# Masking the last query tile's diagonal scores by a TensorE product instead of a select on GpSimd, with new order lists

## The diff under test

For the last tile alone, the select on GpSimd is dropped. A table `mask_t` (0 on and under the diagonal of each head, -1e30 elsewhere) is built on GpSimd near the start, with one memset and one affine_select. Each of the four diagonal units of the last tile then gets a first product, the identity times the table, into the same bank, and the scores' product is added to it. `V.3.0` waits on the exponentials instead of on the selects. The other twelve selects stay. All four order lists are new.

```diff
+        mask_t = sb("mask_t", [P, NG, P], BF16)
...
+            def late_keys():
+
+                pool.first(g.memset(mask_t[:].bitcast(F32), 0.0)).then_inc(pads, 1)
+                pool.wait_ge(pads, 3)
+                pool.first(g.affine_select(out=mask_t[:], in_=mask_t[:], compare_op=ALU.is_ge, fill=NEG, base=0,
+                                pattern=[[0, NG], [1, P]], channel_multiplier=-1)).then_inc(late_rdy, 1)
...
-                pe.first(mm(ps_s[:, s % SCORE_BANKS, :], Ks[:, half, kk, cols(j)], Qs[:, kk, :, cols(i)], start=True, stop=True)).then_inc(sc_mm, 1)
+                masked = GROUPS[n][0] == NT - 1 and j == i
+                if masked:
+
+                    pe.wait_ge(late_rdy, 1)
+                    pe.first(mm(ps_s[:, s % SCORE_BANKS, :], ident_bf[:], mask_t[:], start=True, stop=False))
+                pe.first(mm(ps_s[:, s % SCORE_BANKS, :], Ks[:, half, kk, cols(j)], Qs[:, kk, :, cols(i)], start=not masked, stop=True)).then_inc(sc_mm, 1)
...
-                if j == i:
+                if j == i and t < NT - 1:
                     pe.wait_ge(causal, 4 * (t + 1))
                 else:
                     pe.wait_ge(exp_done, UNITS.index((2 * t + 1, j, 1)) + 1)
```

The order lists, where the prediction speaks of them (the first lines of TensorE's list, then its stretch around the last tile, the same stretch of ScalarE's, and parts of GpSimd's):

```diff
-idle.0.2 idle.0.7 xt.B q.B xt.A r.B k q.A r.A idle.0.3 v idle.0.6 K.0 pr.B.0 pr.B.1 idle.0.2 K.1 M.0.0 M.0.1 idle.0.1 M.0.2
+idle.0.2 idle.0.7 idle.0.3 xt.B r.B q.B xt.A k q.A r.A v idle.0.6 K.0 pr.B.0 pr.B.1 K.1 idle.0.2 M.0.0 M.0.1 idle.0.1 M.0.2
...
-S.3.1.1 S.4.1.0 S.4.1.1 T.5 V.1.0 T.6 V.1.1 S.4.0.0 oT.0 S.4.0.1 M.7.1 S.5.1.0 S.5.1.1 onT.0 V.1.2 S.5.0.0 y.0 S.5.0.1 S.6.0.0
-oT.1 S.6.0.1 T.7 V.2.0 onT.1 S.7.0.0 x2.0 V.2.1 y.1 S.7.0.1 idle.3.2 oT.2 idle.3.7 idle.3.3 onT.2 x2.1 V.3.0 y.2 U.0.0 G.0.0
+S.3.1.1 M.6.1 M.7.0 S.4.1.0 S.4.1.1 M.7.1 S.4.0.0 S.4.0.1 V.1.0 T.6 V.1.1 V.1.2 S.5.1.0 oT.0 S.5.1.1 oT.1 S.5.0.0 onT.0 S.5.0.1
+S.6.0.0 onT.1 y.0 S.6.0.1 y.1 T.7 V.2.0 V.2.1 x2.0 S.7.0.0 S.7.0.1 idle.3.2 oT.2 idle.3.7 idle.3.3 x2.1 onT.2 V.3.0 y.2 U.0.0
...
-E.6.0.0 mT.7 E.6.0.1 E.7.0.0 onT.1 x2.0 oc.2 E.7.0.1 x2.1 onT.2 oc.3 RU.0.0 RG.0.0 RU.1.0 RU.2.0 RG.1.0 onT.3 x2.2 RG.2.0 lexp.0
+E.5.0.1 E.6.0.0 E.6.0.1 mT.7 oc.2 x2.0 E.7.0.0 E.7.0.1 x2.1 onT.2 oc.3 RU.0.0 RU.1.0 RG.0.0 RG.1.0 RU.2.0 onT.3 x2.2 RG.2.0
...
-pw.B pw.A ones sel.0.0.0 sel.0.0.1 sel.0.1.0 root sel.0.1.1 hi.0 sel.1.0.0 hi.1 bl sel.1.0.1 sel.1.1.0 hi.2 hi.3 sel.1.1.1
-sel.2.0.0 hi.4 sel.2.0.1 sel.2.1.0 pad rs.0 sel.2.1.1 sel.3.0.0 sel.3.0.1 sel.3.1.0 rs.1 sel.3.1.1 x2l.0 x2l.1 hi.5 rs.2 x2l.2
+pw.B pw.A late ones sel.0.0.0 sel.0.0.1 sel.0.1.0 root sel.0.1.1 sel.1.0.0 sel.1.0.1 bl hi.0 sel.1.1.0 hi.1 hi.2 sel.1.1.1
+sel.2.0.0 sel.2.0.1 pad hi.3 sel.2.1.0 sel.2.1.1 hi.4 rs.0 rs.1 x2l.0 x2l.1 hi.5 rs.2 x2l.2 rs.3 MN.0 MN.1 MN.2 MN.3 hi.6 MN.4
```

More of the change, by code:

```diff
@@ L63 @@
 TENSOR_ORDER = """
-idle.0.2 idle.0.7 xt.B q.B xt.A r.B k q.A r.A idle.0.3 v idle.0.6 K.0 pr.B.0 pr.B.1 idle.0.2 K.1 M.0.0 M.0.1 idle.0.1 M.0.2
-pr.B.2 pr.B.3 pr.B.4 M.0.3 pr.B.5 M.0.4 pr.B.6 M.0.5 M.0.6 pr.B.7 pr.A.0 pr.A.1 M.0.7 pr.A.2 M.1.0 pr.A.3 pr.A.4 M.1.1 pr.A.5
-M.1.2 T.0 M.1.3 pr.A.6 M.1.4 pr.A.7 M.1.5 M.1.6 S.0.3.0 S.0.3.1 M.1.7 S.0.0.0 M.2.0 S.0.0.1 M.2.1 S.0.1.0 M.2.2 S.0.1.1 M.2.3
-T.1 S.0.2.0 M.2.4 S.0.2.1 M.2.5 gr.0 M.2.6 S.1.3.0 M.2.7 gr.1 S.1.3.1 M.3.0 M.3.1 S.1.0.0 S.1.0.1 gr.2 gr.3 M.3.2 M.3.3 S.1.1.0
@@ L68 @@
-S.1.1.1 M.3.4 M.3.5 flip V.0.0 spread V.0.1 T.2 M.3.6 S.1.2.0 M.3.7 S.1.2.1 M.4.0 S.2.2.0 M.4.1 S.2.2.1 S.2.0.0 M.4.2 M.4.3
-S.2.0.1 S.2.1.0 T.3 V.0.2 V.0.3 T.4 S.2.1.1 M.5.0 M.5.1 S.3.2.0 M.5.2 S.3.2.1 S.3.0.0 M.5.3 S.3.0.1 M.6.0 S.3.1.0 M.6.1 M.7.0
-S.3.1.1 S.4.1.0 S.4.1.1 T.5 V.1.0 T.6 V.1.1 S.4.0.0 oT.0 S.4.0.1 M.7.1 S.5.1.0 S.5.1.1 onT.0 V.1.2 S.5.0.0 y.0 S.5.0.1 S.6.0.0
-oT.1 S.6.0.1 T.7 V.2.0 onT.1 S.7.0.0 x2.0 V.2.1 y.1 S.7.0.1 idle.3.2 oT.2 idle.3.7 idle.3.3 onT.2 x2.1 V.3.0 y.2 U.0.0 G.0.0
@@ new lines @@
+pr.B.2 pr.B.3 pr.B.4 M.0.3 pr.B.5 M.0.4 pr.B.6 pr.B.7 M.0.5 M.0.6 pr.A.0 pr.A.1 M.0.7 M.1.0 pr.A.2 pr.A.3 M.1.1 pr.A.4 pr.A.5
+M.1.2 T.0 M.1.3 M.1.4 pr.A.6 pr.A.7 M.1.5 M.1.6 S.0.3.0 M.1.7 S.0.3.1 M.2.0 S.0.0.0 M.2.1 S.0.0.1 S.0.1.0 M.2.2 T.1 S.0.1.1
+M.2.3 S.0.2.0 M.2.4 gr.0 gr.1 S.0.2.1 M.2.5 M.2.6 S.1.3.0 S.1.3.1 M.2.7 M.3.0 S.1.0.0 gr.2 M.3.1 M.3.2 gr.3 S.1.0.1 M.3.3
+S.1.1.0 M.3.4 S.1.1.1 M.3.5 S.1.2.0 M.3.6 flip V.0.0 spread M.3.7 M.4.0 S.1.2.1 T.2 V.0.1 T.3 M.4.1 M.4.2 S.2.2.0 S.2.2.1 M.4.3
@@ new lines @@
+M.5.0 S.2.0.0 S.2.0.1 M.5.1 S.2.1.0 V.0.2 T.4 S.2.1.1 S.3.2.0 M.5.2 S.3.2.1 M.5.3 S.3.0.0 M.6.0 S.3.0.1 S.3.1.0 V.0.3 T.5
+S.3.1.1 M.6.1 M.7.0 S.4.1.0 S.4.1.1 M.7.1 S.4.0.0 S.4.0.1 V.1.0 T.6 V.1.1 V.1.2 S.5.1.0 oT.0 S.5.1.1 oT.1 S.5.0.0 onT.0 S.5.0.1
+S.6.0.0 onT.1 y.0 S.6.0.1 y.1 T.7 V.2.0 V.2.1 x2.0 S.7.0.0 S.7.0.1 idle.3.2 oT.2 idle.3.7 idle.3.3 x2.1 onT.2 V.3.0 y.2 U.0.0
+U.1.0 G.0.0 oT.3 G.1.0 lg.0 U.2.0 G.2.0 onT.3 x2.2 G.3.0 y.3 U.3.0 idle.4.5 G.0.1 G.1.1 lg.2 U.0.1 U.1.1 lg.1 x2.3 U.2.1 U.3.1
@@ L76 @@
+G.2.1 lg.3 idle.4.2 U.0.2 G.3.1 U.1.2 U.2.2 G.0.2 idle.4.4 G.1.2 U.3.2 rT.1 rT.0 bi.0 bi.1 G.2.2 U.4 rT.2 U.5 rT.3 G.3.2 bi.2
+bi.3 D.0 G.4 G.5 D.1 U.6 D.2 G.6 U.7 G.7 D.3 D.4 G.8 U.8 G.9 D.5 U.9 D.6 U.10 G.10 D.7 G.11 U.11 G.12 D.8 U.12 D.9 G.13 D.10
+U.13 G.14 D.11 U.14 D.12 U.15 G.15 D.13 D.14 D.15
 """.split()
 SCALAR_ORDER = """
-xc.B xc.A k0 q0.B k1 q1.B vv Kl.0 q0.A pr.B.0 pr.B.1 Kl.1 pr.B.2 pr.B.3 q1.A pr.B.4 pr.B.5 pr.B.6 pr.B.7 pr.A.0 pr.A.1 pr.A.2
-pr.A.3 pr.A.4 pr.A.5 mT.0 pr.A.6 pr.A.7 E.0.3.0 E.0.3.1 E.0.0.0 E.0.0.1 E.0.1.0 mT.1 E.0.1.1 E.0.2.0 E.0.2.1 E.1.3.0 E.1.3.1
@@ L81 @@
-E.1.0.0 E.1.0.1 E.1.1.0 E.1.1.1 mT.2 E.1.2.0 E.1.2.1 E.2.2.0 E.2.2.1 E.2.0.0 mT.3 E.2.0.1 E.2.1.0 mT.4 E.2.1.1 E.3.2.0 E.3.2.1
-E.3.0.0 E.3.0.1 E.3.1.0 oc.0 E.3.1.1 mT.5 E.4.1.0 mT.6 E.4.1.1 E.4.0.0 E.4.0.1 E.5.1.0 onT.0 E.5.1.1 oc.1 E.5.0.0 E.5.0.1
-E.6.0.0 mT.7 E.6.0.1 E.7.0.0 onT.1 x2.0 oc.2 E.7.0.1 x2.1 onT.2 oc.3 RU.0.0 RG.0.0 RU.1.0 RU.2.0 RG.1.0 onT.3 x2.2 RG.2.0 lexp.0
-RG.3.0 RU.3.0 RG.0.1 RU.0.1 RG.1.1 RU.1.1 x2.3 RU.2.1 RU.3.1 RG.2.1 RU.0.2 RG.3.1 RU.1.2 lexp.1 RG.0.2 RU.2.2 RU.3.2 lexp.2
@@ L85 @@
-RG.1.2 RG.2.2 lexp.3 rT.0 rT.1 GL.0 rT.2 rT.3 GL.1 RG.3.2 GL.2 RG.4 GL.3 RU.4 GL.4 RG.5 RU.5 RG.6 GL.5 RU.6 RG.7 RU.7 GL.6 RU.8
-RG.8 GL.7 GL.8 RG.9 RU.9 GL.9 RG.10 RU.10 RU.11 GL.10 RG.11 GL.11 RG.12 GL.12 RU.12 RU.13 RG.13 RU.14 GL.13 RG.14 GL.14 RU.15
-RG.15 GL.15
+xc.B xc.A k0 q0.B k1 q1.B vv Kl.0 q0.A pr.B.0 pr.B.1 Kl.1 pr.B.2 pr.B.3 pr.B.4 q1.A pr.B.5 pr.B.6 pr.B.7 pr.A.0 pr.A.1 pr.A.2
+pr.A.3 pr.A.4 pr.A.5 mT.0 pr.A.6 pr.A.7 E.0.3.0 E.0.3.1 E.0.0.0 E.0.0.1 mT.1 E.0.1.0 E.0.1.1 E.0.2.0 E.0.2.1 E.1.3.0 E.1.3.1
@@ new lines @@
+E.1.0.0 E.1.0.1 E.1.1.0 E.1.1.1 E.1.2.0 mT.2 E.1.2.1 E.2.2.0 E.2.2.1 mT.3 E.2.0.0 E.2.0.1 E.2.1.0 E.2.1.1 E.3.2.0 E.3.2.1
+E.3.0.0 mT.4 E.3.0.1 E.3.1.0 oc.0 E.3.1.1 E.4.1.0 E.4.1.1 mT.5 mT.6 E.4.0.0 E.4.0.1 oc.1 E.5.1.0 E.5.1.1 onT.0 E.5.0.0 onT.1
+E.5.0.1 E.6.0.0 E.6.0.1 mT.7 oc.2 x2.0 E.7.0.0 E.7.0.1 x2.1 onT.2 oc.3 RU.0.0 RU.1.0 RG.0.0 RG.1.0 RU.2.0 onT.3 x2.2 RG.2.0
+RG.3.0 lexp.0 RU.3.0 RG.0.1 RG.1.1 RU.0.1 RU.1.1 x2.3 RU.2.1 lexp.1 RU.3.1 RG.2.1 RU.0.2 RU.1.2 lexp.2 RG.3.1 RU.2.2 RG.0.2
+lexp.3 RU.3.2 rT.0 rT.1 GL.0 RG.1.2 rT.2 rT.3 GL.1 RG.2.2 RG.3.2 GL.2 RU.4 RG.4 RG.5 GL.3 RU.5 GL.4 RU.6 GL.5 RG.6 RG.7 RU.7
@@ L88 @@
+GL.6 RG.8 GL.7 GL.8 RU.8 RG.9 RU.9 GL.9 RG.10 RU.10 RG.11 RU.11 GL.10 RG.12 GL.11 RU.12 RG.13 GL.12 RU.13 GL.13 RG.14 RU.14
+GL.14 RU.15 RG.15 GL.15
 """.split()
 VECTOR_ORDER = """
-st.B av.B st.A av.A xn.B xn.A qc.B qs.B qa.B kc ka qc.A kl ql.B k2 qs.A q2.B qa.A Kh.0 ql.A Kh.1 M.0.0 M.0.1 M.0.2 M.0.3 q2.A
-M.0.4 M.0.5 M.0.6 M.0.7 M.1.0 cut.0 M.1.1 M.1.2 M.1.3 M.1.4 M.1.5 M.1.6 M.1.7 M.2.0 cut.1 M.2.1 M.2.2 M.2.3 M.2.4 M.2.5 M.2.6
-M.2.7 M.3.0 M.3.1 wm M.3.2 M.3.3 M.3.4 wtop M.3.5 cut.2 wsq M.3.6 M.3.7 wsc M.4.0 cut.3 M.4.1 M.4.2 M.4.3 cut.4 M.5.0 M.5.1
@@ L94 @@
-M.5.2 M.5.3 cut.5 M.6.0 M.6.1 cut.6 M.7.0 on.0 M.7.1 cut.7 lo.0 x1.0 on.1 x2n.0 lo.1 x1.1 on.2 x2n.1 lo.2 lo.3 lo.4 x1.2 on.3
-x2n.2 lg.0 x1.3 lo.5 x2n.3 lg.1 cs.0 x2l.3 cs.1 rt.0 lg.2 lg.3 rt.1 cs.2 cs.3 rt.2 bi.0 rt.3 bi.1 AC.0 bi.2 AC.1 bi.3 AC.2 AD.0
-AC.3 AD.1 AD.2 AC.4 AD.3 lo.6 AC.5 AD.4 AC.6 AD.5 AC.7 lo.7 AC.8 AD.6 AD.7 AC.9 AC.10 AD.8 AD.9 AC.11 AD.10 AC.12 AD.11 AC.13
+st.B av.B st.A xn.B av.A xn.A qc.B qs.B qa.B kc ka qc.A kl ql.B k2 qs.A q2.B qa.A Kh.0 ql.A Kh.1 M.0.0 M.0.1 M.0.2 M.0.3 q2.A
@@ new lines @@
+M.0.4 M.0.5 M.0.6 M.0.7 M.1.0 cut.0 M.1.1 M.1.2 M.1.3 M.1.4 M.1.5 M.1.6 M.1.7 cut.1 M.2.0 M.2.1 M.2.2 M.2.3 M.2.4 M.2.5 M.2.6
+M.2.7 M.3.0 cut.2 M.3.1 M.3.2 M.3.3 wm M.3.4 wtop M.3.5 M.3.6 wsq M.3.7 cut.3 M.4.0 wsc M.4.1 M.4.2 M.4.3 cut.4 M.5.0 M.5.1
+M.5.2 M.5.3 cut.5 M.6.0 lo.0 M.6.1 cut.6 M.7.0 lo.1 M.7.1 cut.7 on.0 on.1 lo.2 x1.0 x2n.0 x1.1 x2n.1 on.2 lo.3 x1.2 on.3 x2n.2
+lg.0 cs.0 x1.3 rt.0 x2n.3 lg.1 lg.2 x2l.3 cs.1 rt.1 cs.2 lg.3 rt.2 cs.3 bi.0 bi.1 rt.3 AC.0 lo.4 bi.2 AC.1 bi.3 lo.5 AC.2 AD.0
@@ L97 @@
+AD.1 AC.3 AC.4 AD.2 AC.5 AD.3 AD.4 AC.6 lo.6 AC.7 lo.7 AD.5 AC.8 AD.6 AC.9 AD.7 AC.10 AD.8 AD.9 AC.11 AD.10 AC.12 AD.11 AC.13
 AD.12 AC.14 AD.13 AC.15 AD.14 AD.15
@@ L100 @@
 POOL_ORDER = """
```

(12 more changed lines are left out.)

## What the kernel has to compute

```python
x = x + attn(layernorm(x))      # 16 heads of 8, 4 key/value heads, rope, causal
x = x + ffn(layernorm(x))       # 16 experts, 4 chosen for each token

scores = jnp.einsum('bshd,bthd->bhst', q, k) * scale
causal = jnp.tril(jnp.ones((Sx, Sx), dtype=bool))
scores = jnp.where(causal[None, None, :, :], scores, -jnp.inf)
attn = jax.nn.softmax(scores, axis=-1)
out = jnp.einsum('bhst,bthd->bshd', attn, v).reshape(Bx, Sx, Dx)
```

## Baseline

| | |
|---|---|
| time, median of 3 | 111.5 us (111.45 to 111.61) |
| time of the profiled execution | 111.44 us |
| its span, slowest core (all cores) | 109.9 us (109.1 to 109.9) |
| granted TensorE clock, all cores | 0.991 to 1.0 |
| TensorE busy, matmul | 100.7 us (92%) |
| VectorE busy | 88.9 us (81%) |
| ScalarE busy | 80.5 us (73%) |
| GpSimd busy | 61.6 us (56%) |
| the 16 selects of L411 on GpSimd | 10.4 us |
| TensorE's share of the chain that ended last | 82% |

### One profiled run, no edit

The page is one execution under the profiler, slowest core; times in us unless marked ns, Lnnn a source line. Parts: engine busy times, 40 slices in busy tenths (PEclk is TensorE's granted clock), DMA queues, the critical chain, the costliest instruction groups (busy, mean ns, idle before and its releaser), DMA issues.

```text
span 109.9 us, 2296 instructions; the slowest of 8 cores (109.1 to 109.9 us)
## 1 busy us (share of the span) xinstructions
PE 100.7 (92%) x782; PEld 64.2 (58%) x782; DVE 88.9 (81%) x264; ACT 80.5 (73%) x165; POOL 61.6 (56%) x72
## 2 busy tenths in 40 slices
PE   4959989999999999999999998999999999999840
PEld 1425857864773556544444866746776685766730
DVE  0367999999968695938869877888999879999880
ACT  4011577678973789999992899998998998998700
POOL 6942000004020496998476923599499999978600
PEclk9999999999999999999999999999999999999999
DMA  1789998700000000000000000000000000000003
GB/s 48 82 255 322 368 286 267 303 21 3 6 0 0 0 0 6 0 3 0 0 0 0 6 0 0 3 0 6 0 0 0 0 0 6 3 0 3 0 0 96
DMA packets 2748, 5.74 MB, mean 52 GB/s; under 512 B 672, under 2 KB 2096, under 8 KB 2480
## 3 DMA queue, kind: packets, MB, share of 16 engines
q1 hardware_dynamic: 2736, 5.60, 17.4%
HBM read 5.33 MB, written 0.26 MB: 51 GB/s over the span
## 4 chain that ended last, share of the span: by engine, by line
PE 82%; DVE 5%; DMA 4%; ACT 3%; issue 2%; POOL 0%; SPq 0%; DVEq 0%; ACTq 0%
PE ps_s L636 19%; PE ps_o L568 9%; PE ps_s L554 8%; PE ps_m L689 7%; PE ps_m L528 5%; PE ps_s L507 4%; DMA X<-x 4%; PE ps_x L689 4%; PE ps_s L528 3%; PE ps_m L526 2%; PE ps_o L689 2%; PE ps_o L644 2%; PE ps_x L540 2%; PE ps_x L621 2%; PE ps_s L526 1%
## 5 line engine op out<-in xcount | busy, mean ns | idle before, releaser
L426 POOL TENSOR_SCALAR low<-low 128x512 f32<-128x512 f32 x16 | 26.9, 1679 | 7.0 <-ACT low L800 6.1
L756 ACT ACTIVATE probs<-ps_s 128x512 f32<-128x512 f32 x40 | 21.6, 601 | 1.6 <-PE ps_s L554 1.2
L411 POOL TENSOR_SCALAR_AFFINE_SELECT probs<-probs 128x512 f32<-128x512 f32 x16 | 10.4, 662 | 21.4 <-ACT probs L756 21.3
L636 PE MATMUL ps_s<-x2hl,gu_hi 128*128 128x512 f16 (+2 forms) x96 | 20.9, 308 | 0.5 <-ACT low L800 0.3
L939 DVE TENSOR_REDUCE negmax<-ps_m 128x1 f32<-128x512 f32 (+3 forms) x30 | 18.0, 634 | 2.9 <-PE ps_m L528 2.8
L791 ACT ACTIVATE glu<-ps_s,gate_b,w_neg 128x512 f32<-128x512 f32 (+2 forms) x24 | 15.1, 635 | 1.1 <-PE ps_s L636 1.0
L800 ACT ACTIVATE low<-ps_s,up_b,w_neg 128x512 f32<-128x512 f32 (+2 forms) x24 | 14.8, 636 | 0.7 <-PE ps_s L636 0.5
L636 PE MATMUL ps_s<-x2hl,gu_lo 128*128 128x512 f16 (+2 forms) x48 | 14.5, 308 | 0.0
L401 POOL TENSOR_SCALAR gu_hi<-gu_s,w_scale 128x512 f16<-128x512 f32 x8 | 12.9, 1620 | 1.8 <-DVE w_scale L924 1.6
L554 PE MATMUL ps_s<-Qs,Ks 128*128 128x512 bf16 x40 | 13.6, 380 | 0.0
L1019 DVE SCALAR_TENSOR_TENSOR acts<-low,glu 128x512 f32<-128x512 f32 x16 | 11.7, 733 | 1.5 <-POOL low L426 0.9
(11 more groups left out here) (174 smaller groups left out, 188.6 us busy)
## 6 DMA issues: line engine op xcount, KB each, us to landing
gu_s<-gate_up SPq DMA_DIRECT2D x1, 2048.0 KB, 15.3
dn_s<-down SPq DMA_DIRECT2D x1, 1024.0 KB, 15.6
selq_s<-sel_q SPq DMA_DIRECT2D x1, 768.0 KB, 8.6
con<-consts SPq DMA_DIRECT2D x1, 384.5 KB, 6.0
X<-x SPq DMA_DIRECT2D x2, 128.0 KB, 3.4
con_a<-consts_a SPq DMA_DIRECT2D x1, 256.0 KB, 6.8
out<-y_out SPq DMA_DIRECT2D x4, 64.0 KB, 1.6
selk_s<-sel_k SPq DMA_DIRECT2D x1, 192.0 KB, 6.7
```

The lines of the kernel that those rows point to most:

```text
L426: pool.first(g.tensor_scalar(low[:, e % RING], low[:, e % RING], 2 * LIMIT, None, ALU.min)).then_inc(clip_done, 1)
L636: last = pe.first(mm(bank[:, at], w[:, e, which, :], x2hl[:, xp, at], start=(k == 0), stop=(k == 2)))
L756: act.first(a.activation(probs[:, slot(t, j), kk, half, :], ps_s[:, s % SCORE_BANKS, :], ACT.Exp)).then_inc(exp_done, 1)
```

## On the chip

New time over old: 1.0088, so slower.

| | before | after |
|---|---|---|
| time, median of 3 | 111.5 us | 112.39 us (112.37 to 112.46) |
| ratio to before | | 1.0088, 95% interval 1.006 to 1.0116 |
| span of the slowest core | 109.9 us | 110.8 us |
| GpSimd busy | 61.6 us | 59.4 us |
| VectorE busy | 88.9 us | 90.8 us |

The change made the kernel 0.9 us slower. The first lines come from the page of after; the selects' group has shrunk from 16 to 12, as it should.

What follows compares the result with a forecast made beforehand. TensorE was taken to bound the kernel. The terms -0.1 (select), -1.0 (earlier y.1), -0.3 (head) and +0.45 (mask products) gave -0.95 us; with about 0.35 us lost again, 0.6 us remained: 110.9 us, range 110.0 to 111.9.

Steps and rivals of the forecast that it cites:

- the head gains 0.3 us, as its dummy products move to where TensorE waits anyway: Start of TensorE's list: three dummy products of 0.33 us on the chain move to where TensorE waits anyway; -0.3 us.
- an earlier projection of tile 1 (y.1) brings the transpose of its normalised inputs (x2.1) and the first expert product 1 us forward: End of attention: y.1 goes ahead of V.2's eight products (1.06 us), bringing x2.1 and the first expert product forward; -1.0 us.
- the four mask products cost 0.45 us on the path: Last tile's scores on TensorE: four products cost 0.87 us together, two fall into a wait; some +0.45 us on the path.
- the 0.1 us put down for the dropped select: Before V.3.0: the shorter wait without the last tile's selects is worth perhaps 0.1 us, since x2.1 holds TensorE anyway.
- the experts' part gives 0.35 us of the gain back: Experts' part: about 0.35 us of the gain is lost again, as ScalarE and VectorE are nearly as full as TensorE.
- The way named for the other side: Strongest slower case: mask products cost +0.87 us, dummies hold x2.1, head and select give only 0.4 us; about 112.0 us.

## Review

### Why the prediction was wrong

The prediction was 110.9 us, in a range of 110.0 to 111.9; the kernel took 112.39 us, 0.9 us more than before. Two steps failed, each by about 1 us: a gain of 0.3 us at the start, which was a loss of 0.65, and a gain of 1.0 us from an earlier projection, of which nothing was left.

**The main cause of the loss is the new start of TensorE's list.** The kernel before took 112.08 us with that start alone, 0.65 us more than without it, and the changed kernel took 111.78 us with the old start, 0.6 us less. The start costs in two ways. Three more dummy products stand ahead of the first transpose: on the cores that start slowly this transpose then began at 8.00 to 8.14 us in four profiled kernels that have them, and at 7.62 to 7.84 us in four that don't (the latest core of each). And the second transpose stands behind both first projections, so no product is left to run while ScalarE copies it, and TensorE waits 0.47 us; the way from the first transpose to the stacking of the keys grew from 5.68 to 5.96 us, though three dummy products fewer stand in it. Taking out the three dummies alone gave back 0.2 us (112.2 us), but in that profiled execution the nine left took 0.25 us longer than the same nine before the change, so how the loss divides between dummies and transpose isn't settled.

**Point: the head gains 0.3 us, as its dummy products move to where TensorE waits anyway.** This step failed by 0.95 us. It rested on the slowest core alone, core 0 of before, where TensorE indeed stood idle from 6.45 to 7.46 us, waiting for tokens. On core 6 of before there was no such hole: the nine dummies ended at 7.74 us and the normalised tokens were there at 6.16. With the dummies added the cores of this kind became the slowest. The move of the second transpose wasn't weighed at all. Instead of -0.3 the head was worth +0.65 us.

**Point: an earlier projection of tile 1 (y.1) brings the transpose of its normalised inputs (x2.1) and the first expert product 1 us forward.** The projection was earlier, by 1.24 us counted from the first transpose on core 6 (the new list puts it ahead of all sixteen products of tile 2 with the values; the prediction counted eight; ScalarE's copy for it, onT.1, stands two jobs ahead of E.6.0.0 in the new list), but its gain ended in three waits one behind the other. First, VectorE's list has the residual of tile 1 behind the normalising of tile 0, which waited 1.07 us for a small operation of GpSimd that stood behind a weight scaling of 1.99 us. These are rows of after, core 6:

```profile
54.38 1.99 POOL L409 TENSOR_SCALAR gu_hi<-gu_s,w_scale 128x512 f16<-128x512 f32 x1
...
56.35 0.57 POOL L424 TENSOR_TENSOR rstd<-veps,mhalf 128x1 f32<-128x1 f32 x1
...
56.96 0.35 DVE L985 TENSOR_SCALAR x2n<-x,mv,rstd 128x128 f32<-128x128 f32 x1 [1.07 <-POOL rstd L424]
57.22 0.28 DVE L974 TENSOR_TENSOR x<-X,ps_m 128x128 f32<-128x128 f32 x1
```

So y.1 ran at 55.14 us but its result was first used at 57.22. Second, the normalised inputs were there at 59.34 us, while TensorE was still in its ten dummy products until 60.27. Third, with seven of these out, the transpose came 0.77 us earlier but the first expert product only 0.24, since the tile before it had its own wait there (112.24 us). The gain of 1 us came to nothing: from the first exponential to the first expert product the changed kernel took 36.06 us, 0.40 more than before and 0.14 more than in the kernel before with the mask change alone and the old lists.

The new lists also made a wait that the kernels with the old lists don't have. T.1, the turning of the second group's maxima, moved ahead of one score product and one product for the maxima, and TensorE now stands before it, on every core, until VectorE's `mcast` is done (core 6 of after):

```profile
27.17 0.59 DVE L957 CAST mcast<-negmax 128x8 bf16<-128x8 f32 x1
...
28.01 0.39 PE L548 MATMUL ps_x<-ident_bf,mcast 128*4 128x128 bf16 x4 [0.38 <-DVE mcast L959]
```

That is 0.38 us, more than the 0.14 us that the lists cost beyond the mask products. No run took this wait out alone, so its share in the loss is not shown.

**Point: the four mask products cost 0.45 us on the path.** Their length was right, 0.22 us each: with the mask change alone three of them stood ahead of the copy of tile 2's values and delayed it by 0.63 us. But the price in the end was smaller, 0.26 us in the trace and 0.2 us in the time (111.69 us, ratio 1.0012 with an interval of 0.9996 to 1.0028, so the times alone don't prove a loss). The reason given for leaving out two of the four, a wait of TensorE for the copy of tile 2's values, isn't borne out: in the changed kernel this copy ended at 58.23 us, and TensorE, which had worked without a wait from 57.66 (the first of the two) on, reached the transpose that needs it only at 58.74. What paid for part of the products was another wait, 0.25 us before x2.1, that is gone with them. Beside 0.26 us the step was sized too high by 0.2 us, and the 0.1 us put down for the dropped select was the right kind of gain for another reason: not the wait of the value product, but VectorE's step beside the select, which took 0.64 us with it and 0.44 without it.

**Point: the experts' part gives 0.35 us of the gain back.** It gave and took nothing. From the first expert product to the end it took 48.95 us before and 48.91 after, and 48.91 to 48.95 on the slowest core of every kernel tried. With seven dummies out, where the first expert product came 0.24 us earlier, it took 48.93 us, so that gain was passed on whole. An order at the end of it that looked at fault, with one eviction later than before, changed nothing when it was put back (112.41 us).

**The way named for the other side**, 112.0 us, was partly right: it had the dummy products behind tile 2's value products hold x2.1 back, and they did. But it counted 0.4 us of gain in the head and the select, and it put the loss on the mask products (+0.87 us).

### What to carry to other kernels

Before work is moved into a wait near the start, look at that wait on every core, not on the slowest alone: the others may have no such hole, and one of them can be the slowest next. When an engine's order is changed around a copy by another engine, look for the product that filled the copy's time, since a wait of 0.47 us came from one projection moved across one transpose. A step brought forward gains only up to the next job that stands ahead of its user in some in-order list; follow it through each engine's list before it goes into the sum.

### What the runs showed of the hardware

**How fast TensorE starts differs between cores and runs.** The same eleven opening products of 512 columns took 3.95 us on core 0 of the kernel before and 4.88 us on its core 6, and 4.38 us on core 0 of the changed kernel. The chain of waits of the changed kernel (core 6) has both paces:

```profile
1.52 4.87 PE ps_o L449 x11
...
59.34 1.09 PE ps_o L657 x10
```

The first row is 0.44 us for each 512 columns, which is the pace of the 1.2 GHz level (512/1.2 = 427 ns). The second is 0.11 us for each 256 columns, the pace of the 2.4 GHz level (granted clock 1.0 there), and TensorE had been busy for tens of us ahead of it. In that one execution the first transpose, behind the same opening and twelve dummies, began at 6.52 us on core 3 and at 8.01 on core 6, though both had their normalised tokens at 6.17 to 6.18; the twelve dummies took 1.31 us up to it on core 3 and 1.83 us on core 6. So the dummies ahead of the first real product delay most the cores that rise late. The Trainium skill's page "TensorE: Matmul & The Clock Gate", in its "Part 1: The HAM clock gate", says that the point of the rise, and with it the number of slow products, differs between runs of one kernel. The traces agree, by 3.95 against 4.38 us on core 0 of two kernels with the same opening, and show it between the cores of one execution too, by 3.95 against 4.88 us.

**VectorE's normalising step beside a GpSimd operation ended 0.08 us behind it, whatever the length of that one.** The normalising step of VectorE (128x128) took 0.34 to 0.35 us with GpSimd idle. Beside the select that ended at 58.99 it took 0.64 and ended at 59.07; with the mask change alone it ran beside an operation that ended at 59.40, took 0.44 and ended at 59.48. The Trainium skill's page "SBUF — State Buffer", section "SBUF: two separate sides", says that the two engines share one port pair, that GpSimd's operations and some of VectorE's need it, and that whoever has it keeps it for the whole instruction while the other stands still. The trace agrees: the end of the neighbour decides, at 0.44 against 0.64 us. So a select taken from GpSimd can shorten a step of VectorE that never waited for its result.
